# Leaving out the identity turns in TensorE's waits while a pre-LN block's pipeline fills

## The edit

The six calls of `keep_busy`, with 4, 8, 6, 5, 12 and 4 turns (39 in all), the function and its constants are deleted. The 44 and 10 turns ahead of the first xn stay, as do all waits and all other instructions and their order.

```diff
-    BEFORE_FIRST_TOKENS, BEFORE_PI, BEFORE_SPREAD, BEFORE_NEXT_SPREAD, BEFORE_STRIPS, BEFORE_TOKENS = 4, 8, 6, 5, 12, 4
...
-            def keep_busy(n, bank):
-
-                for k in range(n):
-                    transpose(acc[:, bank, k % HT * P:(k % HT + 1) * P], ident[:])
-
...
             logit_strips(0, 0)
             pe.wait_ge(w_saved, GROUPS)
-            keep_busy(BEFORE_FIRST_TOKENS, 2)
             logit_tokens(0)
             project_w(1, 0)
             stage_xn(1, 1, xt_lo_ready, 3)
 
-            keep_busy(BEFORE_PI, 2)
             pi_to_rows(0)
-            keep_busy(BEFORE_SPREAD, 2)
             pe.wait_ge(wt_lo, 3)
             pe.wait_ge(widen_ready, 3 + STRIPS)
             spread_pi(0, 0)
...
             pe.wait_ge(w_saved, GROUPS + 1)
-            keep_busy(BEFORE_NEXT_SPREAD, 0)
             spread_pi(0, 1)
             project_w(1, 3)
             pe.wait_ge(w_saved, GROUPS + 2)
-            keep_busy(BEFORE_STRIPS, 1)
             logit_strips(1, 1)
-            keep_busy(BEFORE_TOKENS, 1)
             logit_tokens(1)
             project_y(0, 0)
```

## What the kernel has to compute

```python
def attn(x, W_qkv, temp, W_out, b_out):          # x: layernorm of the input
    w = (x @ W_qkv.T).reshape(B, N, h, d).transpose(0, 2, 1, 3)
    norm = jnp.sqrt(jnp.sum(w * w, axis=-2, keepdims=True))
    w_normed = w / jnp.maximum(norm, 1e-12)
    logits = jnp.sum(w_normed * w_normed, axis=-1) * temp[None, :, :]
    Pi = jax.nn.softmax(logits, axis=1)
    Pi_n = Pi / (jnp.sum(Pi, axis=-1, keepdims=True) + 1e-08)
    dots = jnp.einsum('bhn,bhnd->bhd', Pi_n, w * w)[:, :, None, :]
    out = -(w * Pi[..., None]) * (1.0 / (1.0 + dots))
    return out.transpose(0, 2, 1, 3).reshape(B, N, D) @ W_out.T + b_out

def ffn(x, weight, disha):                       # x: layernorm of the input
    pooled = x.reshape(*x.shape[:-1], x.shape[-1] // r, r).sum(axis=-2)
    return jnp.einsum('bsd,od->bso', x, weight) + pooled @ disha

x = x + attn(layernorm(x), ...)
x = x + ffn(layernorm(x), ...)
```

## The kernel as it stood

| | before |
|---|---|
| time, median of 3 (us) | 402.73 |
| lowest to highest (us) | 402.14 to 402.77 |
| time of the profiled execution (us) | 402.71 |
| span of the profiled execution (us) | 400.9 |
| PE busy | 390.1 us (97%), 3019 matmuls |
| DVE busy | 336.8 us (84%) |
| POOL busy | 309.2 us (77%) |
| ACT busy | 289.5 us (72%) |
| mean granted TensorE clock | 0.998 |

### Profiler output for the unedited kernel

How to read it: one execution, slowest core, us unless ns; L and a number is a source line. 1 busy time by engine, 2 the same in 40 slices (tenths; PEclk the granted TensorE clock), 3 DMA queues, 4 the chain that set the end, 5 groups by cost and what they waited for, 6 DMA issues and landing times.

```text
span 400.9 us, 8348 instructions
## 1 busy us (share of the span) xinstructions
PE 390.1 (97%) x3019; PEld 356.5 (89%) x3019; DVE 336.8 (84%) x832; ACT 289.5 (72%) x641; POOL 309.2 (77%) x326
## 2 busy tenths in 40 slices
PE   8898999999999999999999999999999999999896
PEld 8676989899899989989898998989899998988895
DVE  5899988888888888988988898798889887787986
ACT  3687597795959779595977869597786969575341
POOL 2596478888797978889697888969788896945482
PEclk9999999999999999999999999999999999999999
DMA  7600020504013050502305050220505020201013
GB/s 264 226 29 2 4 102 2 210 2 185 27 79 132 2 211 1 208 4 99 114 1 212 2 210 2 108 103 2 210 2 211 0 106 3 105 2 78 29 78 133
DMA packets 6536, 35.07 MB, mean 87 GB/s; under 512 B 928, under 2 KB 1888, under 8 KB 2656
## 3 DMA queue, kind: packets, MB, share of 16 engines
q1 hardware_dynamic: 6496, 34.54, 23.1%
HBM read 17.76 MB, written 16.78 MB: 86 GB/s over the span
## 4 chain that ended last, share of the span: by engine, by line
PE 93%; DVE 3%; ACT 2%; issue 1%; POOL 0%; DVEq 0%; ACTq 0%; POOLq 0%
PE acc L1151 45%; PE acc L1140 21%; PE stage L1100 14%; PE logit L1195 4%; PE spread L1221 4%; PE spread L1100 2%; PE logit L1100 2%; PE acc L1100 1%; DVE xt_lo L684 1%; DVE ln_stats L740 1%; ACT xt_hi L483 1%; ACT xn L555 0%; PE logit L1228 0%; DVE x1t_lo L684 0%; DVE x L864 0%
## 5 line engine op out<-in xcount | busy, mean ns | idle before, releaser
L353 POOL TENSOR_TENSOR x<-x,z_scaled 128x512 f32<-128x512 f32 x60 | 77.2, 1299 | 14.1 <-ACT z_scaled L525 14.1
L340 POOL TENSOR_TENSOR u_lo<-u_ch,u_hi 128x1024 fp32r<-128x1024 f32 x29 | 69.9, 2410 | 8.5 <-ACT u_hi L501 8.5
L345 POOL TENSOR_TENSOR x_tok<-x_tok,bias 128x2048 f32<-128x2048 f32 x16 | 73.7, 4611 | 0.0
L1151 PE MATMUL acc<-wf_hi,x1t_hi 128*128 128x256 f32 x256 | 54.5, 294 | 1.6 <-DVE x1t_lo L684 1.5
L864 DVE TENSOR_TENSOR x<-x_tok,acc 128x512 f32<-128x512 f32 x64 | 42.3, 678 | 14.9 <-PE acc L1151 14.6
L1151 PE MATMUL acc<-wo_hi,u_hi 128*128 128x256 f32 x256 | 54.1, 293 | 0.4 <-ACT z_scaled L525 0.4
L371 POOL TENSOR_TENSOR ln_rstd<-ln_var,neg_half 128x8 f32<-128x8 f32 (+1 forms) x34 | 52.3, 1537 | 2.7
L483 ACT ACTIVATE x1t_hi<-stage 128x1024 fp32r<-128x1024 f32 (+1 forms) x32 | 32.1, 1002 | 30.3 <-PE stage L1100 30.3
L1151 PE MATMUL acc<-wf_hi,x1t_lo 128*128 128x256 f32 x256 | 51.6, 283 | 0.0
L1151 PE MATMUL acc<-wo_hi,u_lo 128*128 128x256 f32 x256 | 51.5, 283 | 0.0
L1151 PE MATMUL acc<-wo_lo,u_hi 128*128 128x256 f32 x256 | 51.4, 282 | 0.0
(11 more groups left out here) (117 smaller groups left out, 912.2 us busy)
## 6 DMA issues: line engine op xcount, KB each, us to landing
x_tok<-in_L_attn_x_dram SPq DMA_DIRECT2D x15, 1024.0 KB, 5.5
out_dram<-x SPq DMA_DIRECT2D x15, 1024.0 KB, 4.2
x_tok<-in_L_attn_x_dram SPq DMA_DIRECT2D x2, 512.0 KB, 5.3
out_dram<-x SPq DMA_DIRECT2D x4, 256.0 KB, 2.5
raw_q<-in_L_attn_W_qkv_dram SPq DMA_DIRECT2D x1, 256.0 KB, 4.8
raw_f<-in_L_ffn_weight_dram SPq DMA_DIRECT2D x1, 256.0 KB, 6.5
raw_o<-in_L_attn_W_out_dram SPq DMA_DIRECT2D x1, 256.0 KB, 6.8
bias<-in_L_attn_b_out_dram SPq DMA_DIRECT2D x1, 128.0 KB
```

The source lines that it names most:

```text
L340: nc.gpsimd.tensor_tensor(u_lo[:, c], u_ch[:, c], u_hi[:, c].bitcast(F32), ALU.subtract).then_inc(u_lo_ready, 1)
L345: nc.gpsimd.tensor_tensor(x_tok[:, slot], x_tok[:, slot], bias[:].unsqueeze(1).to_broadcast([P, TILES, D]), ALU.add).then_inc(biased, 1)
L353: nc.gpsimd.tensor_tensor(x1[:, q, pair], x1[:, q, pair], z_scaled[:, pair], ALU.add).then_inc(out_ready, 1)
L1151: ins = nc.tensor.matmul(acc[:, bank, j * D:(j + 1) * D], a[:, c, tok], w[:, c], start=(n == 0 and c == 0), stop=(n == 2 and c == CH - 1))
```

## Forecast, written ahead of the run

TensorE was taken as all but always busy from the first y product on. The likeliest sum was 402.73 us minus 0 to 0.3, plus nothing; with the weight of a relapse 402.8 us, range 402.0 to 405.5.

## On the chip

Run time stayed within half a per cent, up by 0.48%.

| | before | after |
|---|---|---|
| median (us) | 402.82 (7 runs) | 404.70 (7 runs) |
| lowest to highest (us) | 402.14 to 403.44 | 403.72 to 405.02 |
| ratio, 95% interval | 1 | 1.0048 [1.0038, 1.0058] |
| span of the profiled execution (us) | 400.9 | 403.2 |
| mean granted clock, profiled execution | 0.998 | 0.991 |

Without the 39 turns the kernel is slower by 1.9 us, or 0.48%. TensorE has 39 matmuls fewer and is busy for 1.8 us less, and the span of the profiled execution is 2.3 us longer.

What follows compares the result with a forecast made beforehand.

Steps and rivals of the forecast that it cites:

- The turns delay no real work: In the first two batches, each real TensorE instruction stays where its operand puts it; 0 to 0.3 us of gain allowed.
- 0 to 0.3 us of gain: Allowed in all for turns that overhang a release by a few hundredths of a us.
- The clock decides: Second question: whether TensorE runs slower without the turns, which may buy the clock; a relapse was put at 2.5 us.
- The rival named for it: Clock falls to 1.2 GHz in the stretch from 35.4 us, kernel ends near 405.2 us; somewhat less likely than not.
- The stretch is never empty for more than about 2 us: From 35.4 to 39.5 us, idle stretches of about 2.0 and 1.1 us; reason for holding a clock fall somewhat less likely.
- Only one stretch was looked at: Clock forecast weighed 35.4 to 39.5 us, where TensorE without the turns has only the 1.07 us of the strips.
- A relapse costs 5 us at half pace, 2.5 us: Size of a clock fall, the slow pace at the kernel's start having lasted about 5 us.
- Paid in full: A relapse of 2.5 us would lengthen the kernel by all of it, since the dense work begins at 40 us.

## Looking back

### Why the prediction was right and wrong

The forecast was 402.8 us with a range of 402.0 to 405.5 us, and no change was held the likeliest (0.49, against 0.43 for slower). The kernel took 404.70 us, 0.48% slower: inside the range, but by the way that was held the less likely.

The main cause: without the identity turns (39 matmuls whose results nobody reads, in six waits of the first two batches) TensorE's granted clock falls to 1.2 GHz twice, from 30.6 to 34.0 us and from 40.9 to 44.3 us, each time after dense work has begun again behind waits that nothing fills. The two falls cost about 1.1 and 1.2 us, TensorE is the engine that sets the end, and so the span grew from 400.9 to 403.2 us. With half the turns back at each of the six places no execution of 12 fell, and the kernel took 402.61 us (ratio 0.9998 [0.9988, 1.0008]). The clock, and not the waits as such, is what costs: with only the 8 and 6 turns around the pi rows kept, the 8 executions of 12 with a lower clock had a median of 403.45 us and the other four 402.64 us.

- **The turns delay no real work.** Right. Counted from the first turn of xn, the turns of the pi rows start at 28.15 - 10.91 = 17.24 us without the identity turns and at 28.20 - 11.03 = 17.17 us with them, and the first spread at 18.34 against 18.26 us. Even the 0 to 0.3 us of gain that was allowed for did not come. TensorE's idle time took the place of the turns: it grew from 0.51 to 2.01 us ahead of the strips and from 0.47 to 1.01 us ahead of the second logit turns.
- **The clock decides.** Right as a question. The rival named for it was one fall to 1.2 GHz in the stretch from 35.4 us, with the kernel near 405.2 us. Its kind of effect is what came, but as two falls, the first of them at 30.6 us, ahead of that stretch.
- **"The stretch is never empty for more than about 2 us", so the clock holds, somewhat more likely than not.** This is the step that failed. By the mean clock it fell in 7 of 7 executions, and in six of them twice. The longest single idle time ahead of the first fall was 0.89 us, and ahead of the second 2.01 us. So the length of the longest wait was the wrong thing to weigh: what stood ahead of each fall was two waits with a short piece of work between them (0.89 and 0.66 us, then 2.01 and 1.01 us), and filling half of each was enough. Nor is the fall certain where the waits are open: with the 8 and 6 turns around the pi rows kept and the rest out, it came in 8 executions of 12, and one that was traced idled 1.86 and 1.01 us at a clock of 1.00 throughout.
- **Only one stretch was looked at.** For the clock the prediction weighed the waits from 35.4 to 39.5 us alone. It passed over those around the pi rows, 0.89 and 0.66 us at 27 to 29 us, where 14 of the turns stood. Half of the loss arose there: with only those 14 out, 4 executions of 10 fell, and they took 403.56 to 404.19 us.
- **A relapse costs 5 us at half pace, 2.5 us.** Too large as a term. A fall lasted 3.4 us and cost about 1.1 or 1.2 us, less than 3.4 x 0.5 = 1.7. In the first, the matmuls took 1.6 us longer (29.93 to 34.34 us, against 29.97 to 32.79 in before), but 0.5 us of that lay where TensorE would have waited for VectorE's u_ch anyway: it idles 0.54 us there in the traced kernel that keeps only the 8 and 6 turns. In the second, the y matmuls took 1.46 us longer. The 5 us had been read from the slow turns at the start of the kernel. Two falls of half the size brought the 404.7 us close to the 405.2 us of the rival; that closeness is luck, two errors that cancel.
- **Paid in full.** Right: the 2.24 us lost by the turn of x1 at 52.82 us are still there at the end (2.3 us).

What stays open: which of the two stretches fell in an execution of an experiment was not traced, since none of their six profiled executions had a fall; it rests on which turns were out. And the falls in after are more frequent, six in seven executions with both, than the 8 in 12 (second stretch open) and 6 in 12 (first stretch open) would make if the two were independent; why they come together was not tried. Nor do the runs show what decides, from one execution to the next, whether the clock falls.

### What to carry to other kernels

Filler matmuls in waits that another engine releases cost nothing that could be measured here. Judge them by the granted clock behind the wait, not in it: look in fine windows at the dense work that follows. In four of the kernels with fewer turns the profiled execution showed no fall, though 4 to 8 of the 10 or 12 executions had one, so count the executions by their mean clock before believing one profile or a median of three. Half of the turns did here what all of them did, so their number need not match the wait. And in a kernel whose end is set by TensorE, what a fall had cost by 53 us was still there at 403 us.

### What the runs showed of the hardware that I had not expected

**The spread between the profiled executions goes with the pace at the start.** The first 44 turns took between 6.54 and 7.75 us in the traces, though the granted clock reads 1.00 there; in before it was 10 turns in the first 2.0 us and 11 in 1.0 us from 7.65 us on. Nearly the whole spread between the profiled executions is this, the kernels told by the turns they keep at the six places:

| turns kept | first turn of xn at (us) | span (us) | span less that (us) |
|---|---|---|---|
| 0, 0, 0, 0, 12, 4 | 9.97 | 400.1 | 390.1 |
| 0, 8, 6, 0, 0, 0 | 10.48 | 400.6 | 390.1 |
| 2, 4, 3, 2, 6, 2 | 10.56 | 400.8 | 390.2 |
| 4, 8, 6, 5, 12, 4 (before) | 11.03 | 400.9 | 389.9 |
| 0, 8, 6, 0, 12, 4 | 11.11 | 401.2 | 390.1 |
| 4, 8, 6, 5, 0, 0 | 11.11 | 401.0 | 389.9 |
| 4, 0, 0, 5, 12, 4 | 11.19 | 401.2 | 390.0 |
| none (after) | 10.91 | 403.2 | 392.3 |

The last column agrees within 0.4 us for seven kernels and stands 2.1 to 2.4 us higher in the one whose clock fell. The windows of PE of the fastest and of one of the slowest starts show how the pace rises, columns as above; first the kernel with 12 and 4 turns:

```profile
3.65:5.65 2.00, 2.00 (x15) 1.00 0.99 316
5.65:6.65 1.00, 1.00 (x12) 1.00 1.01 304
```

and the one with 8, 6, 12 and 4:

```profile
3.65:5.65 2.00, 2.00 (x11) 1.00 0.93 313
5.65:6.65 1.00, 1.00 (x7) 1.00 1.03 328
```

Up to the first turn of xn these two kernels run the same instructions. The Trainium skill, "TensorE: Matmul & The Clock Gate", section "Part 1: The HAM clock gate", says that the number of matmuls ahead of the rise of the clock differs between runs of one kernel. The traces fit this by their pace, with first turns of xn 1.1 us apart; the granted clock itself reads 1.00 in all of these windows, so that the pace is the clock's is not shown.

**A mean clock of 0.998 need not cost anything.** In before the missing share lies behind TensorE's last matmul: the window from 399 to 401 us reads 0.63 with PE idle in all of it:

```profile
399.00:401.00 2.00, 0.00 (x0) 0.63 0.25 98
```
